# Context splits, opening order, last denominators and the output end of a perceiver block

## The edit

Opening: the context pieces 2 and 3 are loaded and split ahead of the second weight, and TensorE's first projections wait for high parts alone; the low parts of the context and of the weights are waited for at the second and third product.

```diff
 SyncE
                 load_ctx(0, 0)
                 load_ctx(0, 1)
+                load_ctx(0, 2)
+                load_ctx(0, 3)
                 load_w(1)
                 sp.dma_start(x1[:, 0, :], x[0]).then_inc(x0_in, 16)
-                load_ctx(0, 2)
-                load_ctx(0, 3)
 VectorE
-                split_w(0)
-                split_ctx(0, 0)
-                split_ctx(0, 1)
+                for s in range(4):
+                    split_ctx(0, s)
+                    if s == 1:
+                        split_w(0)
                 split_w(1)
-                split_ctx(0, 2)
-                split_ctx(0, 3)
 TensorE, project_v
                         if half == NEXT_V:
-                            pe.wait_ge(stage_lo, 8 * (b + 1) + 2 * kb + 2)
+                            pe.wait_ge(stage_hi if first_uses(b) else stage_lo, 8 * (b + 1) + 2 * kb + 2)
+                    if first_uses(b) and c == 0 and term:
+                        pe.wait_ge(*((stage_lo, 2 * kb + 2) if term == 1 else (w_lo_ready, 1)))
...
-                pe.wait_ge(w_lo_ready, 1)
+                pe.wait_ge(w_hi_ready, 1)
```

Splits of the next batch's context, on VectorE (ScalarE's high parts move alike: pieces 0 to 3 go into the third group, 4 to 7 between the bank copies of the fourth):

```diff
                     for g in range(G):
-                        maximum(b, g, 0)
-                        if g == 3 and not last:
-                            split_ctx(b + 1, 3)
-                        for kb in range(1, KB):
+                        for kb in range(KB):
                             maximum(b, g, kb)
...
                             split_k(nb, ng, 0)
+                        if not last:
+                            if g == 2:
+                                split_ctx(b + 1, 0)
+                            if g == 3:
+                                split_ctx(b + 1, 6)
                         for part in range(4):
                             if ahead and part == 1:
                                 split_k(nb, ng, 1)
+                                if g == 2 and not last:
+                                    split_ctx(b + 1, 2)
-                            add_probs(b, g, part)
+                            if not (last and g == 3):
+                                add_probs(b, g, part)
...
-                                if g == 2 and part < 3:
-                                    split_ctx(b + 1, part)
+                                if g == 2 and part == 0:
+                                    split_ctx(b + 1, 1)
+                                if g == 2 and part == 2:
+                                    split_ctx(b + 1, 3)
                                 if g == 3:
                                     if part == 0:
                                         split_xt(b + 1)
-                                    if part < 2:
-                                        split_ctx(b + 1, 6 + part)
+                                        split_ctx(b + 1, 7)
```

Last group of the last batch: neither VectorE nor GpSimd adds exponentials; TensorE sums them with ones, unit by unit, into a projection bank:

```diff
+                def last_denominators(u):
+                    if u == 0:
+                        pe.wait_ge(k_low, 16 * B)
+                        pe.wait_ge(proj_act, use(B - 1, LAST_V))
+                    for i in range(2):
+                        for j in range(GH):
+                            last = pe.matmul(proj[0][HD * j:HD * j + HD, 0:T], ones[:, 0:HD],
+                                             probs[:, u % 4, 512 * i + P * j:512 * i + P * j + P],
+                                             start=u == 0 and i == 0, stop=u == UNITS - 1 and i == 1, tile_position=(0, HD * j))
                     last.then_inc(pv_done, 1)
...
-                denominators(B - 1, 3)
                 project_out(B - 1)
```

Output end: `combine` is gone. The gathers from `obuf`, now of seven experts, and the stores of the output run during the eighth expert. The eighth expert's rows are not stored in `obuf`; a list `last_rows` tells for each of its slots the token and the gate, and its result is added to the output rows by slot:

```diff
 GpSimd, experts
+                gp.wait_ge(o_stored, 16 * CT * (E_ - 1))
+                for t in range(B):
+                    for k in range(TOPK):
+                        gp.indirect_dma_start(pair[:, t, k, :], None, obuf,
+                                              bass.IndirectOffsetOnAxis(ap=slot_i[:, k, t:t + 1], axis=0)).then_inc(got[t // 4], 16)
+                gp.wait_ge(whose_ready, 3)
+                gp.wait_ge(stored, 16 * B)
+                for i in range(CT):
+                    gp.indirect_dma_start(final[:, i, :], None, rows_out, ...).then_inc(final_in, 16)
+                for i in range(CT):
+                    gp.wait_ge(final_ready, i + 1)
+                    gp.indirect_dma_start(rows_out, ..., final[:, i, :], None, ...).then_inc(final_out, 16)
+                gp.wait_ge(final_out, 16 * CT)
 VectorE, experts
                     split_h(e, 2)
+                    if last:
+                        for t in range(5):
+                            add_pairs(t)
+                        for f in range(4):
+                            split_h(e, 3, range(f, f + 1))
+                            if f < 3:
+                                add_pairs(5 + f)
...
+                for i in range(CT):
+                    dve.wait_ge(o_turned, CT * (E_ - 1) + i + 1)
+                    dve.wait_ge(final_in, 16 * CT)
+                    dve.scalar_tensor_tensor(final[0:ROWS[i], i, :], turned[i][0:ROWS[i], :], whose[0:ROWS[i], i, 1:2],
+                                             final[0:ROWS[i], i, :], ALU.mult, ALU.add).then_inc(final_ready, 1)
 TensorE, experts: the last quarter column by column, each column transposed behind the next
+                def last_output(e):
...
+                    pe.wait_ge(h_ready, 16 * e + 16)
+                    for i in range(EC):
+                        for f in range(4):
...
+                        last.then_inc(b_done, 1)
+                        if i:
+                            turn_column(e, i - 1)
+                    turn_column(e, EC - 1)
```

More of the change, by code:

```diff
@@ L281, in body @@
                     if not last:
-                        for s in (SLOTS, SLOTS + 1):
+                        for s in range(SLOTS, 8):
                             load_ctx(b + 1, s)
                     stack_k(b, 3)
-                    if not last:
-                        for s in (SLOTS + 2, SLOTS + 3):
-                            load_ctx(b + 1, s)
                 body(0, False)
@@ L591, in finish_group @@
                 def finish_group(b, g, steps):
-                    dve.wait_ge(group_done, 4 * b + g + 1)
-                    steps.did(dve.reciprocal(rden[:, :], po[:, T:2 * T]))
+                    if isinstance(b, int) and b == B - 1 and g == 3:
+                        dve.wait_ge(pv_done, UNITS * G * B)
+                        steps.did(dve.reciprocal(rden[:, :], proj[0][:, 0:T]))
+                    else:
+                        dve.wait_ge(group_done, 4 * b + g + 1)
+                        steps.did(dve.reciprocal(rden[:, :], po[:, T:2 * T]))
                     steps.wait()
@@ L609, in _ @@
                 normalise(0)
-                split_w(2)
-                split_k(0, 0, 0)
                 split_ctx(0, 4)
                 split_ctx(0, 5)
-                split_xt(0)
-                split_k(0, 0, 1)
+                split_w(2)
                 split_ctx(0, 6)
                 split_ctx(0, 7)
+                split_xt(0)
+                for kb in range(KB - 1):
+                    split_k(0, 0, kb)
                 split_q(0)
-                split_k(0, 0, 2)
-                split_k(0, 0, 3)
+                split_k(0, 0, KB - 1)
                 def add_x(b):
@@ L713, in wait_bank @@
                 def wait_bank(b, at):
-                    if isinstance(b, int) and b == -1 and at in (LAST_V, LAST_V + 1):
+                    if first_uses(b) and at in (LAST_V, LAST_V + 1):
                         return
@@ L721, in wait_bank, with first_uses @@
                         pe.wait_ge(k_low, 16 * of + 4 * g + kb + 1)
+                def first_uses(b):
+                    return isinstance(b, int) and b == -1
                 def project_v(b, half, piece, term):
@@ L827, in times_v @@
                                              start=ck == 0, stop=ck == KC - 1, tile_position=(0, HD * j))
+                    if not (isinstance(b, int) and b == B - 1 and g == 3):
+                        last.then_inc(pv_done, 1)
+                def last_denominators(u):
[7 more added lines that the diff above has]
+                                             start=u == 0 and i == 0, stop=u == UNITS - 1 and i == 1, tile_position=(0, HD * j))
                     last.then_inc(pv_done, 1)
@@ L915, in body @@
                                 times_v(b, g, 2 * pair - 1)
+                                if last and g == 3:
+                                    last_denominators(2 * pair - 2)
+                                    last_denominators(2 * pair - 1)
                             if g == 0 and pair == 0 and not first:
@@ L925, in body @@
                         times_v(b, g, UNITS - 2)
+                        if last and g == 3:
+                            last_denominators(UNITS - 2)
                         times_v(b, g, UNITS - 1)
+                        if last and g == 3:
+                            last_denominators(UNITS - 1)
                 body(0, False)
```

(58 more changed lines are left out.)

175 lines of the change are left out of this document (99 added, 76 removed).

## The computation

```python
x = x + xattn(layernorm(x), ctx)      # ctx 8 x 2048 x 512, 16 heads of 32, softmax over 2048
x = x + quantised_attn(layernorm(x))  # 8-bit fake quantisation, 16 heads
x = x + ffn(layernorm(x))             # router: top 2 of 8 experts, 321 rows each

# the last layer, cut
logits = xf @ router_w.T
k_probs, k_idx = top_k(softmax(logits), 2);  k_probs /= k_probs.sum(-1)
rank = position of each (token, k) in its expert;  keep = rank < 321
buf[flat_e, slot] += where(keep, xf[token_id], 0)
out_buf = silu(buf @ w1) @ w2                       # w1 8 x 512 x 2048, w2 8 x 2048 x 512
combined = sum over k of out_buf[flat_e, slot] * keep * k_probs
```

## Where the time went without the edit

| | us |
|---|---|
| median of three runs | 1901.54 |
| the profiled execution's own time | 1901.13 |
| its span in the trace | 1899.6 |
| TensorE busy (share of the span) | 1658.3 (87%) |
| VectorE busy | 1175.3 (62%) |
| ScalarE busy | 773.6 (41%) |
| GpSimd busy | 432.3 (23%) |

### Profiler output for the unedited kernel

One profiled execution on the slowest core, in us unless ns is written; L12 is line 12 of the kernel. 1 busy time (PEld: TensorE's weight loads), 2 busy tenths in 40 slices (PEclk: granted clock), 3 DMA queues, 4 the chain that ended last, 5 costly groups with the idle time before them and its releaser, 6 DMA issues. The chain is left out here.

```text
span 1899.6 us, 42285 instructions
## 1 busy us (share of the span) xinstructions
PE 1658.3 (87%) x17402; PEld 1141.5 (60%) x17402; DVE 1175.3 (62%) x1333; ACT 773.6 (41%) x970; POOL 432.3 (23%) x364
## 2 busy tenths in 40 slices
PE   5899799999999998998998996848339999999991
PEld 3556566666666666666665663726217777777771
DVE  4667457567567567567657664686756656666632
ACT  4335244435336335345354342156524434443420
POOL 1322131232222212312222365330140000000003
PEclk9999899999999999999999996868659999999996
DMA  6434233142142242232322342400364455545404
GB/s 221 119 85 107 68 96 95 43 112 79 43 112 79 50 106 79 64 91 80 82 83 72 77 121 65 146 1 3 132 234 171 146 198 182 191 147 182 138 15 147
DMA packets 101311, 202.21 MB, mean 106 GB/s; under 512 B 24892, under 2 KB 24892, under 8 KB 101038
## 3 DMA queue, kind: packets, MB, share of 16 engines
q1 hardware_dynamic: 91454, 170.74, 30.4%
q0 software_dynamic: 9712, 29.23, 4.9%
HBM read 127.57 MB, written 18.91 MB: 77 GB/s over the span
## 5 line engine op out<-in xcount | busy, mean ns | idle before, releaser
L566 DVE TENSOR_REDUCE mx<-sc 128x4 f32<-128x2048 f32 x128 | 293.2, 2291 | 77.6 <-PE sc L775 77.0
L428 ACT ACTIVATE probs<-sc 128x1024 f32<-128x1024 f32 x256 | 248.3, 1025 | 68.9 <-PE sc L808 68.9
L392 ACT ACTIVATE v_sb<-proj 128x512 f32<-128x512 f32 x128 | 76.4, 597 | 381.0 <-PE proj L736 381.0
L588 DVE TENSOR_TENSOR acc_v<-acc_v,probs 128x1024 f32<-128x1024 f32 x96 | 137.5, 1432 | 108.8 <-ACT probs L428 107.3
L331 POOL TENSOR_TENSOR acc_g<-probs 128x1024 f32<-128x1024 f32 x32 | 75.5, 2359 | 518.1 <-ACT probs L428 518.0
L736 PE MATMUL proj<-w_hi,ctx_hi 128*128 128x256 f16 x1024 | 159.8, 280 | 22.1 <-DVE ctx_lo L528 19.3
L1002 DVE SCALAR_TENSOR_TENSOR w_lo<-stage_w,w_hi 128x2048 f16<-128x2048 f32 x64 | 144.4, 2289 | 43.5 <-ACT w_hi L996 43.4
L736 PE MATMUL proj<-w_hi,ctx_lo 128*128 128x256 f16 x1024 | 158.8, 279 | 0.0
L736 PE MATMUL proj<-w_lo,ctx_hi 128*128 128x256 f16 x1024 | 158.1, 278 | 0.0
L2012 PE MATMUL po<-h_lo,w_hi 128*128 128x321 f16 x512 | 154.1, 301 | 0.0
L2012 PE MATMUL po<-h_hi,w_lo 128*128 128x321 f16 x512 | 154.0, 301 | 0.0
(11 more groups left out here) (273 smaller groups left out, 2802.0 us busy)
## 6 DMA issues: line engine op xcount, KB each, us to landing
stage_w<-in_w SPq DMA_DIRECT2D x64, 1024.0 KB, 6.0
stage<-in_ctxT SPq DMA_DIRECT2D x64, 512.0 KB, 5.5
ks<-k_hi SPq DMA_DIRECT2D x256, 128.0 KB, 2.3
ks<-k_lo SPq DMA_DIRECT2D x128, 128.0 KB, 2.4
wq_f<-in_wiT POOLq DMA_DIRECT2D x24, 256.0 KB, 4.1
xbuf<-zeros SPq DMA_DIRECT2D x20, 256.0 KB
obuf<-o_sb POOLq DMA_DIRECT2D x16, 256.0 KB, 2.5
xg<-xbuf POOLq DMA_DIRECT2D x14, 256.0 KB, 5.5
```

The source lines that it names most:

```text
L392: act.activation(v_sb[:, half, 2 * n:2 * n + 2, :], proj[where % 2][:, :].rearrange("p (c d) -> p c d", c=2), ACT.Copy, scale=1.0 / WSCALE ...
L428: act.activation(probs[:, u % 4, :], unit_scores(u), ACT.Exp, scale=1.0 / sqrt(HD)).then_inc(e_ready, 1)
L566: dve.tensor_reduce(mx[:, :, kb], sc[:, :, :], AX.X, ALU.max).then_inc(m_read, 1)
L588: dve.tensor_tensor(acc_v[:, :], acc_v[:, :], probs[:, (0, 0, 1, 2)[part], :], ALU.add).then_inc(sum_v, 1)
```

## Forecast, written ahead of the run

The prediction took TensorE, busy 87% of the span, to bound the kernel, with the change acting where it stands still. Its sum was 1901.5 - 29 - 6 - 12 - 3 + 2 = 1853.5, about 1854 us, range 1843 to 1868.

## Measured

The edit saved 3.1% of the run time.

The changed kernel took 1842.1 us (median of four runs, 1840.96 to 1844.61) beside 1900.86 us for the kernel before: a ratio of 0.9691, 95% interval 0.9668 to 0.9714, 58.8 us less. The forecast was 1854 us, range 1843 to 1868; the time lies 0.9 us under the range. The execution that was traced, 1844.61 us, is the slowest of the four, and its span is 1.9 to 4.2 us longer than those of the others.

A forecast was written before the change was run, and what follows sets the result against it.

The forecast's parts named there:

- The loop: Middle batches: one of two maximum waits goes and the last context splits come earlier; 1.7 us a batch, seven times, -12 us.
- The end: After the last matmul: gathers, sums and stores of seven experts run under the last expert; net -29 us.
- The tail: Behind the last expert's last matmul: one column's read-out, transposes, three scaled adds and three scatters, about 9 us.
- The stall: In the last expert: VectorE's sums between the last splits hold TensorE up about 3 us.
- The opening: Start of the kernel: high parts begin about 2.3 us earlier, the second wait of 4.5 us mostly goes; net -6 us.
- a floor: Start of the kernel: the loads stay a limit on the gain there, which was put at -6 us net.
- The last group: The 5.7 us wait on GpSimd's sum goes, eight added rounds of denominators cost TensorE 4 to 6 us; net -3 us.
- the added products: Last batch's final group: eight added rounds of denominators cost TensorE 4 to 6 us.
- the projection at a higher clock: Behind the last batch's final group: the projection may keep a higher clock; no size given.
- The router: Between cross attention and experts: more small vector operations, +2 us.

## Afterwards

### Why the prediction missed

What made the kernel 58.8 us faster (1900.86 to 1842.1 us): the largest single part is the low float16 halves of the context pieces 6 and 7, which VectorE now makes earlier in each batch. TensorE stood 2.1 us in every batch in front of a key projection that waited for them. With this move alone the kernel took 1879.69 us beside 1899.88, 20.2 us less; all moves of the middle together gave 22.3 us. The second is the output end, where the gathers and sums of seven experts run under the eighth: alone it gave 1884.39 us, 15.5 us less. Both are shown by runs. The rest, 21.0 us by difference of these medians, is for the most part the opening (8.9 us in the traces) and the last group of the last batch (7.5 us). Neither was run alone, so they rest on the two traces, and 4.6 of the 21.0 us lie within what the medians leave open.

The loop. The prediction counted 5.0 us of TensorE waits a batch, 2.9 on the row maxima and 2.1 on the low parts of the context, expected 1.7 of the 5.0 us back, and summed seven batches to 12 us. This term is the step that failed. The middle shrank by 22.9 us in the traces. The wait on the low parts, 15.1 us in all, did not shrink but vanished: pieces 6 and 7 had their place in the fourth group of a batch behind exponentials and sums, and VectorE had 2.35 us of idle time shortly ahead of the late split. The prediction named that move in half a sentence and gave it no price of its own, though the rows it had read gave one, 10.4 us in five batches, which is 14.6 us in seven. On the maxima it was right that one of two waits in a batch goes; that took 5.1 us off. With only this part of the change, piece 3's split moved out of the maximum phase, a batch at the full clock took 136.7 us in place of 137.6, but the short spells of the low clock were more frequent in its trace, and the kernel took 1900.32 us beside 1899.88, nothing gained. The clock in the loop has no term in the prediction.

The end. The prediction took 41.9 us behind the last matmul, put 9 us in their place and 3 us for a stall, and wrote 29 us net. Measured are 14.0 us in their place and 10.6 us more inside the experts, 17.3 us net. That the gathers fit under the last expert was right: they ran from 1785 to 1806 us of an expert that ended at 1829. Three terms were off.
- The tail was 14.0 us, not 9: the last scatter is issued 6.2 us after the last matmul, and 7.9 us more pass until the end, of which the 9 us had room for under 3.
- The stall was foreseen, at 3 us, and measured 3.7, but the low clock behind it was not: a dozen matmuls at the lower level added 1.7 us. With VectorE's last four sums behind its last splits the stall was gone, the stretch from the first expert on 5.5 us shorter in the trace, and the kernel took 1838.82 us.
- The cost of sending the list of the last expert's slots was missing. Its eight scatters, with rows of 8 bytes, run beside the weight loads of the first expert, and the loads landed in 11.7 us in place of 7.8. TensorE waited 5.6 us in place of 2.0. With the scatters sent later the wait was 1.6 us and the kernel took 1838.53 us.

The opening. Forecast 6 us, measured 8.9 in the traces. The start 2.4 us earlier and the end of the second wait, 4.5 us, were right. The loads were called a floor; for TensorE they were none, since it was busy without a wait from 15.8 to 40.4 us, and a third wait of 2.2 us, which had no term, went as well.

The last group. Forecast 3 us, measured 7.5. The wait of 5.7 us on GpSimd's sum went, and the added products cost TensorE 4.6 us by their rows, within the 4 to 6 us that were said. The term that was named without a number, the projection at a higher clock, was worth 2.7 us (6.40 to 3.70), nearly the forecast of the whole step.

The router. Forecast 2 us more, measured none: the first transposes of the experts are 39.3 us earlier, exactly as the end of the cross attention is, so the added small operations are off the path.

The errors cancelled in part, and that the time fell only 0.9 us outside the range is owed to this: 10.9 us too little for the loop, 7.4 for opening and last group and 2 for the router stand against 11.7 us too much for the end. The sum came out 8.5 us short of the 56.5 us of the spans and 10.8 short of the 58.8 us of the medians.

### What to carry to other kernels

When a change moves several pieces of work, price each move by the wait that ends with it, and ask for each whether the wait shrinks or vanishes: a wait on one piece of work that is made late without need goes whole. Compare repeated stages one by one and at the same granted clock: here 0.9 us a batch less waiting on the maxima made a batch 0.9 us shorter at the full clock, and the mean batch hardly shorter, because low spells of 1.7 us came more often. Work taken from the end into the last stage is paid for there, in stalls and in the clock behind them, and small scattered writes beside large loads delay the loads.

### What the runs showed of the hardware

- Eight scatters that write at most 321 rows of 8 bytes in all, running beside 1 MB loads, raised the loads' median landing from 8.1 to 11.7 us, with slices of the running loads down to 104 and 101 GB/s where about 400 is usual.
- The same eight float32 matmuls of 512 columns took 6.40 us at a granted clock of 0.57, behind an idle stretch of TensorE, and 3.70 us at 1.00.
- The low clock came after the idle stretch and not in it: it was still full while TensorE stood from 1816.3 to 1820.0 us and when it resumed, and 0.50 from 1822 to 1824 us, with TensorE busy. In the kernel before it also stood at 1.00 through the first 14.8 us, in which TensorE did nothing.
- In the loop a wait of 2.0 to 2.1 us was at times followed by a short spell at the lower clock, which made a batch 1.7 us longer (137.6 to 139.3 us, 134.5 to 136.2 us). In the trace without waits of that length there, all five batches took 135.4 to 135.7 us.
